# Cross-attention: one maximum over two query-major score banks, values copied by ScalarE, and another order of the step

## What was changed

Each maximum over a bank with b below 4 becomes, together with its neighbour's, one maximum over both `ps_s` banks, taken at the odd slot. The other work of TensorE moves behind odd slots. The query-major scores run at t-3 and the key-major ones at t-5, so one more tile is normalized in the first stage. The values are computed by eight products, by parity of the head, into `ps_b`, and ScalarE copies them; their bias goes through w_out into the bias of the output. The DMA order, the GpSimd order and the slots of the early expert products move along. The diff, cut to its core:

```diff
-AHEAD_STEPS = 4
-NORMED = (6, 7, 8, 11)
+AHEAD_STEPS = 5
+AHEAD_STACKS = 3
+NORMED = (6, 7, 8, 11, 12)
...
-    LAGS = 9
-    LATE = 4
+    LAGS = 8
+    EARLIER = 3
+    LATE = 5
...
-        def values(i, s, ps):
-            for pair in range(2):
-                m = pe.matmul(ps[:, pair * P:(pair + 1) * P], z[:, s, pair * P:(pair + 1) * P], c["w_v"][:], start=True, stop=True)
+        def values(i):
+            for kb in range(KB):
+                for g in range(2):
+                    m = pe.matmul(ps_b[64 * g:64 * g + 64, 64 * kb:64 * kb + 64].rearrange("p (x d) -> p x d", d=D2),
+                                  z[:, i % Z_SLOTS, 64 * kb:64 * kb + 64],
+                                  c["w_v"][:].rearrange("p (x g d) -> p g x d", g=2, d=D2)[:, g],
+                                  start=True, stop=True, skip_group_check=True)
             m.then_inc(v_done, 1)
...
# TensorE, between: the slot u and the tile of each part
-   u 0: w_ct(t-7)   u 2: gate(t-9)   u 2, 3: weighted(t-5, 1) in halves   u 3: onT(t-6)
-   u 4: zT3(t-8), turn_tops(t-3)   u 7: oq(t-5), w_out(t-6)
-   u 8, 9: weighted(t-4, 0) in halves   u 10: project(t)   u 11: values(t-2)
+   u 1: weighted(t-6, 1)   u 3: zT3(t-8), w_ct(t-7), turn_tops(t-4)   u 5: oq(t-6)
+   u 7: gate(t-8), weighted(t-5, 0), values(t-3)   u 9: onT(t-6), project(t)   u 11: w_out(t-6)
...
# ScalarE
+        def copy_values(i, s):
+            act.wait_ge(v_done, i + 1)
+            want(act, o_done, 2 * (i - 2))
+            for g in range(2):
+                r = slice(64 * g, 64 * g + 64)
+                m = nc.scalar.copy(v_bd[r, s, :, :, :, 16 * g:16 * g + D2].rearrange("p n h k d -> p k (n h) d"),
+                                   ps_b[r, 0:D].rearrange("p (k x d) -> p k x d", k=KB, d=D2))
+            m.then_inc(v_copied, 1)
...
# VectorE
-        def value_blocks(i, s, ps):
-            ...
         def maxima(i, s, u):
             n, b = u // BANKS, u % BANKS
+            if b < 4 and b % 2 == 0:
+                return
             dve.wait_ge(s_done, BOTH * i + u + 1)
...
             if b < 4:
-                dst, src = top[:, s, b % 2, n, b // 2, 1:3], ps_s[b % 2][:, 0:2 * W_IN].rearrange("p (u w) -> p u w", u=2)
+                dst, src = top[:, s, :, n, b // 2, 1:3], by_query[:, :, 0:2 * W_IN].rearrange("p g (u w) -> p g u w", u=2)
...
-            nc.vector.tensor_reduce(dst, src, AX.X, ALU.max).then_inc(max_done, 1)
+            nc.vector.tensor_reduce(dst, src, AX.X, ALU.max).then_inc(max_done, 2 if b < 4 else 1)
```

More of the change, by code:

```diff
@@ L453 @@
 EARLY_VALUES = 2
+BIASED = 14
 VALUED = (10, 11)
@@ L471 @@
 W_IN = 192
+Z_SLOTS = 4
 BANKS = 6
@@ L507, in ctx_attention @@
     rstd = sb("b_rstd", [P, SLOTS, 1])
-    z = sb("b_z", [P, SLOTS, D])
+    z = sb("b_z", [P, Z_SLOTS, D])
+    out_bias = sb("b_out_bias", [P, 1])
     split = sb("split", [P, SLOTS, 2, 3, D], BF16)
@@ L538, in ctx_attention @@
     v_done = sem("b_v_done")
+    bias_turned = sem("b_bias_turned")
+    bias_done = sem("b_bias_done")
     part0_done = sem("part0_done")
@@ L636, in first_parts, with second_parts @@
             spread_part(s, 1, 0)
-        def other_parts(i, s):
+        def second_parts(i, s):
             sp.wait_ge(part1_done, i + 1)
@@ L642, in other_parts, with third_parts @@
             spread_part(s, 1, 1)
+        def third_parts(i, s):
             sp.wait_ge(part2_done, i + 1)
@@ L681, in early @@
                     first_parts(i, i % SLOTS)
-                    other_parts(i, i % SLOTS)
-                if t == first + 4 and i < AHEAD_STEPS - 1:
+                    second_parts(i, i % SLOTS)
+                    third_parts(i, i % SLOTS)
+                if t == first + 4 and i < AHEAD_STACKS:
                     stack_half(i, i % SLOTS, 0)
@@ L690, in body @@
         def body(t, turn, s0):
[L691 to L696, removed]
+            new = live(t, 1) and t - 1 >= AHEAD_STEPS
+            i, s = t - 1, (s0 - 1) % SLOTS
             if t == AHEAD_STEPS:
                 sp.wait_ge(ones_stacked, 32)
[L699 to L710, removed]
+            if live(t, 3) and t - 3 >= AHEAD_STACKS:
+                stack_half(t - 3, (s0 - 3) % SLOTS, 1)
+            if new:
+                first_parts(i, s)
+            if live(t, 4):
+                write_tops(t - 4, (s0 - 4) % SLOTS)
+            if new:
+                second_parts(i, s)
+            if live(t, 2):
+                stack_half(t - 2, (s0 - 2) % SLOTS, 0)
+            if live(t, 4):
+                stack_tops(t - 4, (s0 - 4) % SLOTS)
+            if live(t, 5):
+                i5, s5 = t - 5, (s0 - 5) % SLOTS
+                want(sp, gated_done, i5 - 2)
+                sp.dma_start(enc[:, s5, :], n_tiles[i5]).then_inc(enc_loaded[s5], 16)
+            if new:
+                third_parts(i, s)
         return body, early
@@ L766, in body @@
         def body(t, turn, s0):
-            if live(t, 3):
-                part_tops(t - 3, (s0 - 3) % SLOTS)
+            if live(t, 4):
+                part_tops(t - 4, (s0 - 4) % SLOTS)
+            if live(t, 7):
+                i, s = t - 7, (s0 - 7) % SLOTS
+                pool.wait_ge(yr_done, i + 1)
+                pool.wait_ge(enc_loaded[s], 16 * (i // SLOTS + 1))
+                want(pool, f_done, i)
+                pool.tensor_tensor(gated[:], yr[:], enc[:, s, :], ALU.mult).then_inc(gated_done, 1)
+            if live(t, 0):
+                want(pool, v_done, t + 1 - Z_SLOTS)
+                deviations(t, s0)
+                pool.tensor_scalar(z[:, t % Z_SLOTS, :], xres[:, t, :], mv[:, s0, 0:1], rstd[:, s0, :], ALU.subtract, ALU.mult).then_inc(norm_done, 1)
             if live(t, 1) and t - 1 >= AHEAD_STEPS:
@@ L808, in score, with weighted @@
             return m
[L810 to L818, removed]
+        def weighted(i, s, n):
+            pe.wait_ge(v_copied, i + 1)
+            pe.wait_ge(exp_done, BOTH * i + BANKS * (n + 1))
+            want(pe, oT_copied, 2 * i + n)
+            for kb in (1, 3, 0, 2):
                 for hp in range(HP):
@@ L824, in weighted, with project @@
                                   start=(kb == 1), stop=(kb == 2), skip_group_check=True)
-            if half == 1:
-                m.then_inc(o_done, 1)
-        def project(i, s, ps):
+            m.then_inc(o_done, 1)
+        def project(i, ps):
             pe.wait_ge(norm_done, i + 1)
@@ L832, in project @@
             for qk in range(2):
-                m = pe.matmul(ps[:, qk * D:(qk + 1) * D], c["w_qk"][:, qk, :], z[:, s, :], start=True, stop=True)
+                m = pe.matmul(ps[:, qk * D:(qk + 1) * D], c["w_qk"][:, qk, :], z[:, i % Z_SLOTS, :], start=True, stop=True)
             m.then_inc(qk_done, 1)
-        def values(i, s, ps):
-            for pair in range(2):
-                m = pe.matmul(ps[:, pair * P:(pair + 1) * P], z[:, s, pair * P:(pair + 1) * P], c["w_v"][:], start=True, stop=True)
+        def values(i):
[5 more added lines that the diff above has]
+                                  start=True, stop=True, skip_group_check=True)
             m.then_inc(v_done, 1)
@@ L871, in early @@
                 if t == first + 1 and what == "project":
-                    project(i, i % SLOTS, ps_b)
+                    project(i, ps_b)
                 if t == first + 2 and what == "bank free":
@@ L876, in early @@
                 if t == first and what == "project":
-                    values(i, i % SLOTS, ps_b)
+                    values(i)
                 if t == first + 1 and what == "bank free":
                     pe.wait_ge(v_copied, i + 1)
+            if t == BIASED and what == "project":
+                pe.matmul(ps_b[:, 0:E], c["w_out"][:], c["b_v"][:], start=True, stop=True).then_inc(bias_turned, 1)
+            if t == BIASED + 1 and what == "bank free":
+                pe.wait_ge(bias_done, 1)
             if t == TURNED and what == "project":
@@ L891, in between @@
         def between(t, s0, u):
[L893 to L913, removed]
+            if u == 1 and live(t, 6):
+                want(pe, logits_copied, t - 8)
+                weighted(t - 6, (s0 - 6) % SLOTS, 1)
+            if u == 3 and live(t, 8):
                 i, s = t - 8, (s0 - 8) % SLOTS
@@ L917, in between @@
                 want(pe, rest_done, 2 * min(t, TILES))
-                want(pe, topT_copied, min(t - 3, TILES))
+                want(pe, topT_copied, min(t - 4, TILES))
                 for ch in range(2):
@@ L921, in between @@
                 m.then_inc(zT3_done, 1)
-            if u == 4 and live(t, 3):
-                i, s = t - 3, (s0 - 3) % SLOTS
+            if u == 3 and live(t, 7):
+                pe.wait_ge(gated_done, t - 7 + 1)
+                pe.matmul(ps_b[:, 0:D], c["w_ct"][:], gated[:], start=True, stop=True).then_inc(f_done, 1)
+            if u == 3 and live(t, 4):
                 want(pe, rest_done, 2 * min(t, TILES))
                 want(pe, zT3_copied, t - 8)
-                turn_tops(i, s, ps_a)
```

(147 more changed lines are left out.)

10 lines of the change are left out of this document (removed).

## The computation

```
x = x + attn(layernorm(x))
x = x + xattn(layernorm(x), ctx)
x = x + moe(layernorm(x))

def xattn(mask, encodings):           # mask: 32 x 64 x 256
    qkv = mask.transpose(0, 2, 1) @ w_in.T + b_in
    q, k, v = split(qkv)              # 8 heads of 8 channels
    scores = einsum('bqhd,bkhd->bhqk', q, k) / sqrt(8)
    attn = softmax(where(|q - k| <= 64, scores, lowest))
    o = einsum('bhqk,bkhd->bqhd', attn, v) @ w_out.T + b_out
    y = relu(o.transpose(0, 2, 1)) * encodings
    return einsum('nit,io->not', y, w_ct) + b_ct
```

## The kernel as it stood

| what | value |
|---|---|
| median of 3 runs | 479.23 us (478.1 to 479.78) |
| profiled execution, its own time | 475.84 us |
| its span | 473.9 us |
| PE busy (TensorE) | 413.5 us, 87% |
| DVE busy (VectorE) | 328.1 us, 69% |
| ACT busy (ScalarE) | 238.7 us, 50% |
| POOL busy (GpSimd) | 199.0 us, 42% |
| PE busy from 200 to 230 us | 25.50 of 30 us |
| PE busy from 370 to 400 us | 28.55 of 30 us |
| granted clock of TensorE, mean | 0.981 |

### Its profile

One profiled execution on the slowest core, in us unless ns is written; L12 is line 12 of the kernel. 1 busy time (PEld: TensorE's weight loads), 2 busy tenths in 40 slices (PEclk: granted clock), 3 DMA queues, 4 the chain that ended last, 5 costly groups with the idle time before them and its releaser, 6 DMA issues. The chain is left out here.

```text
span 473.9 us, 14837 instructions
## 1 busy us (share of the span) xinstructions
PE 413.5 (87%) x5986; PEld 268.3 (57%) x5986; DVE 328.1 (69%) x684; ACT 238.7 (50%) x536; POOL 199.0 (42%) x318
## 2 busy tenths in 40 slices
PE   3779999988999777778898999999899999989797
PEld 1335766755656555555565665666566555544476
DVE  1577988898788756777877778887778122448752
ACT  2236667555554426566656666665666554432300
POOL 6557778665655302344445545544533210240000
PEclk9889999999999989999999999999999999998899
DMA  5700025611000001544453344445440000000022
GB/s 170 265 13 24 14 63 161 191 45 55 26 0 3 10 1 55 154 140 128 143 148 116 116 139 142 133 135 154 123 121 22 8 24 2 0 1 1 0 90 89
DMA packets 45913, 38.23 MB, mean 81 GB/s; under 512 B 5270, under 2 KB 38934, under 8 KB 45846
## 3 DMA queue, kind: packets, MB, share of 16 engines
q1 hardware_dynamic: 45846, 37.29, 25.9%
HBM read 21.47 MB, written 15.73 MB: 78 GB/s over the span
## 5 line engine op out<-in xcount | busy, mean ns | idle before, releaser
L1113 DVE TENSOR_REDUCE b_top<-b_ps_s 128x2 f32<-128x384 f32 (+1 forms) x192 | 113.1, 598 | 41.0 <-PE b_ps_s L806 38.3
L1048 ACT ACTIVATE b_prob<-b_ps_t 128x384 f32<-128x384 f32 (+1 forms) x192 | 100.8, 540 | 75.4 <-PE b_ps_t L806 75.2
L806 PE MATMUL b_ps_t<-stack 51*64 51x128 bf16 (+1 forms) x1024 | 65.9, 229 | 0.0
L806 PE MATMUL b_ps_s<-stack 48*64 48x128 bf16 (+1 forms) x1024 | 64.0, 229 | 0.0
L798 PE MATMUL b_ps_s<-band_in,identb 64*64 64x256 bf16 x256 | 35.3, 289 | 22.8 <-DVE b_top L1113 18.8
L806 PEld LDWEIGHTS b_ps_t<-stack 51*64 51x64 bf16 x1024 | 49.4, 107 | 0.0
L822 PE MATMUL b_ps_o<-b_prob,b_v_bd 128*32 128x192 f32 (+1 forms) x1024 | 47.9, 305 | 0.0
L806 PEld LDWEIGHTS b_ps_s<-stack 48*64 48x64 bf16 x1024 | 47.1, 106 | 0.0
L798 PEld LDWEIGHTS b_ps_s<-band_in,identb 64*64 64x64 bf16 x256 | 13.3, 103 | 48.7 <-DVE b_top L1113 32.4
L798 PE MATMUL b_ps_t<-band_in,identb 64*64 64x256 bf16 x256 | 37.4, 290 | 3.0 <-DMA stack<-top_rows 1.6
L199 POOL TENSOR_TENSOR qk_cos<-qk,consts 128x512 f32<-128x512 f32 x16 | 24.1, 1508 | 27.5 <-DVE qk L416 25.2
(11 more groups left out here) (195 smaller groups left out, 956.9 us busy)
## 6 DMA issues: line engine op xcount, KB each, us to landing
stack<-qk_terms SPq DMA_DIRECT2D x128, 96.0 KB, 2.3
qk_terms<-split SPq DMA_DIRECT2D x32, 192.0 KB, 2.5
qk_terms<-split SPq DMA_DIRECT2D x32, 128.0 KB, 2.2
consts<-in_consts SPq DMA_DIRECT2D x4, 645.0 KB, 5.5
xres<-in_x SPq DMA_DIRECT2D x16, 128.0 KB, 2.3
qk_terms<-split SPq DMA_DIRECT2D x32, 64.0 KB, 1.8
enc<-in_ctx SPq DMA_DIRECT2D x16, 128.0 KB, 2.2
out<-x_out SPq DMA_DIRECT2D x8, 256.0 KB, 2.2
```

Of the source, the lines that this page charges most:

```text
L806: m = pe.matmul(ps[64 * x:64 * x + 64, col:col + w], left[r, s, at, 64 * kb:64 * kb + 64], right[r, s, at, tok:tok + w], start=False, stop ...
L1048: nc.scalar.activation(prob[:, n, START[b]:START[b] + COLS[b]], ps_t[u % 2][:, 0:COLS[b]], ACT.Exp, scale=float(D2) ** -0.5).then_inc(exp_ ...
L1113: nc.vector.tensor_reduce(dst, src, AX.X, ALU.max).then_inc(max_done, 1)
```

## On the chip

Slower: a run takes 0.65% more time than it did.

| | before | after |
|---|---|---|
| median | 479.23 us (475.91 to 480.26, 7 runs) | 482.43 us (480.82 to 483.66, 7 runs) |
| ratio to before | 1 | 1.0065, 95% interval 1.0034 to 1.0096 |
| profiled execution, its own time | 475.84 us | 483.25 us |
| span of that execution | 473.9 us | 481.4 us |
| mean granted clock in it | 0.981 | 0.961 |

The kernel became slower by 0.65%; 471.5 us had been forecast. The two profiled executions lie further apart than the medians, and their granted clocks differ, so the comparison goes by steps at full clock. A step is taken from the start of one product that writes `gated` on GpSimd to the start of the next; every step has one. First the kernel before, then the kernel after: window, its length, then the busy time of PE, PEld, DVE, ACT and POOL, and the clock.

The account below looks back on a forecast made before the run. TensorE was taken to bound the changed stage, mostly waiting for maxima; 0.9 us a step saved less 0.3 for values gave 0.6 in 14 steps, 8 us, so 471.5 us, with a range of 464 to 480.

Parts of the forecast that it names:

- TensorE is the bound, and what it lacks is mostly the wait for maxima: Changed stage: TensorE busy 27.3 of thirty us; masks wait 17.5 us for maxima, about 1.3 us of each step.
- a relieved VectorE as the cure: VectorE, each step: paired maxima save 0.5 us, value additions leaving it 1.15 us more; 0.9 us of TensorE's wait goes.
- 0.97 us had been estimated: VectorE: length of a paired maximum of 768 columns, from the slope between 552 ns for 384 and 692 for 512.
- The 0.5 us a step forecast for four pairs: VectorE, each step: a paired maximum saves 0.13 us against two single ones, so four pairs save 0.5 us.
- The other work of TensorE, now put behind every odd bank, covers it: TensorE behind odd banks: weighted values, transposes and projections cover the about 0.97 us maximum; only the step's end is thin.
- falling by 0.6: Each of 14 steps: 0.9 us of wait goes, less 0.3 for values, so 0.6 us gained, 8 us in all.
- The rival, half of each paired maximum left open, 489 us: Behind odd banks with too little work: 28 us open against 17.5 saved, about 489 us; slower by over 0.3%: chance 0.16.
- Values, +0.3 us a step on TensorE: TensorE, eight narrower value products: 0.71 us a step becomes 0.83, with weight loads perhaps 1.0; 0.3 us is charged.
- The ends of the stage, put at "nothing certain": First stage's extra normalized tile costs about what it saves later; the tail drains a step sooner, nothing certain.

## Afterwards

### Why the prediction was wrong

The gain stayed out because in the new order TensorE waits 1.70 us in a step for two maxima and a copy that stand behind other, waiting work on VectorE and ScalarE; with that order mended and nothing else changed the kernel took 466.45 us. The loss on top lies outside the middle steps: in the two profiles TensorE is idle for 11.93 us at the end of the stage, where it was for 4.70, and a part of the clock's stays open. The steps of the prediction, one by one:

**TensorE is the bound, and what it lacks is mostly the wait for maxima: right for the kernel before.** TensorE was busy 12.52 of 13.61 us of a step. It was wrong to take a relieved VectorE as the cure. VectorE fell from 10.82 to 9.07 us a step, with a paired maximum of 955 ns (0.97 us had been estimated), and the wait for maxima hardly moved: 17.5 us before, 15.0 us after. In the new order VectorE was not late because it was full, but because of what stood ahead of the maximum in its order.

Two statements of the Trainium skill, the page Perfetto Trace Analysis, section Optimizing Scalar/DVE Operations, bear on this. It gives a VectorE instruction on PSUM about 125 ns of overhead, and says that grouping can improve throughput if the engine is saturated. VectorE was not, at 10.82 of 13.61 us, and the saving was smaller here: a paired maximum is 149 ns shorter in the rows than two single ones (2 x 552 - 955), but with single maxima in the new order VectorE was busy only 0.18 us a step more, 45 ns a pair. The 0.5 us a step forecast for four pairs was too much by that measure. The page also says that where VectorE isn't saturated but causes bubbles on other engines, "breaking up instructions may allow work to be completed sooner"; the traces agree with that, since with the maxima broken up again the kernel took 471.86 us.

**"The other work of TensorE, now put behind every odd bank, covers it": this step failed, and it is the main cause.** The work was there; the maximum did not start when its banks were written. In the new order TensorE waits three times in a step. The mask of slot 2 waits 0.34 us for the first paired maximum, which stands behind two operations of 0.88 us together (what the bf16 parts of queries and keys leave over) that wait for ScalarE. The mask of slot 7 waits 0.62 us for the maximum of slot 5, which stands behind the residual sum. The product with w_out waits 0.74 us for the copy of its input, `onT`, that stands on ScalarE behind the exponential of slot 10. That is 1.70 us, more than the 1.09 us that TensorE lacked before, so the step went from 13.61 to 13.69 us instead of falling by 0.6; on the mean of ten it fell by 0.12 us.

The runs show it. With the copy of onT moved one slot up and two parts of VectorE's work (those two operations, and the residual sum with its statistics) put behind the maxima, nothing else, the step fell to 12.35 us, the mean of ten from 13.65 to 12.56 us, and the kernel took 466.45 us, 0.969 of the kernel before (no run moved the residual sum alone). With only the two operations moved behind the paired maximum it took 472.89 us, 0.984. With only the copy moved, the wait came back at slot 2 (0.34 to 0.80 us), the step fell by 0.13 us, and the kernel took 475.99 us, 0.990: so taking one wait away can leave the next one longer.

**The rival, half of each paired maximum left open, 489 us: right in kind, wrong in size and place.** The pairing does cost. Single maxima in the new order brought the ratio from 1.0065 to 0.9805, and in the mended order from 0.969 to 0.959, with VectorE busier both times. The first is mostly place: paired, the maximum of the first bank moves from ahead of the two operations to behind them. The second, 0.26 us a step (0.37 us on the mean of ten), is the pairing itself.

**Values, +0.3 us a step on TensorE: this term was mis-sized, it is nothing.** The four value passes of the kernel before kept TensorE busy for 0.71 us of a step, and the sixteen narrower ones that replace them for 0.69 us (window, its length, PE and PEld; the kernel before, then the kernel after):

```profile
281.16:294.77 13.61, 0.71 (x4) 0.52 (x4) 1.00 0.46 135
275.66:289.35 13.69, 0.69 (x16) 0.55 (x16) 1.00 0.37 108
```

That TensorE is busy 11.86 us a step instead of 12.52 comes from elsewhere. The weighted values take 2.59 us instead of 3.00; what makes the rest was not separated. On ScalarE the copies took 370 ns each, as estimated, and cost nothing that shows: with them handed to VectorE, the kernel took 483.97 us, and the wait for onT stayed at 0.75 us.

**The ends of the stage, put at "nothing certain": they lost.** The middle steps explain that no gain came, but not the loss of 3.2 us, since ten of them together were no longer than before (136.49 and 137.67 us). At the end of the stage TensorE was idle for 11.93 us instead of 4.70. Of that, these are the two largest waits (total, times, longest); before, the wait for maxima made 0.4 us there and that for onT did not show.

```profile
PE b_ps_b L971 <- ACT onT L1109: 5.1, 5, 1.8
PE b_ps_s L812 <- DVE b_top L1137: 2.6, 4, 0.8
```

Even in the mended order with single maxima TensorE was idle for 8.3 us there; no run took this end apart.

The clock has a part that stays open. In the profile of the changed kernel it is half (1.2 of 2.4 GHz) from about 178.4 to 188.6 us, at the hand-over between the stages, and again for 3.4 us each near 344 and 371 us; in the profile of the kernel before it is half for 3.4 us at the hand-over, and full from there to the end of the stage. From 175 to 180 us TensorE was busy for 2.65 of 5 us in the changed kernel, and for 2.44 in the kernel before, where the clock stayed full, so that stretch does not tell the two apart. Runs of the kernel before at a mean clock of 0.961, on the chip of the experiments, took 483.3 and 483.7 us, and the changed kernel at that clock 483.3 to 483.7 us. Whether the change lowers the clock, and by what, the runs here don't separate.

### What to carry to other kernels

Before an engine is relieved, look at what stands ahead of the awaited instruction in that engine's own order, and at what that in turn waits for; an engine with a third of its time idle can still be late at the one point that counts. Two short reductions let the first buffer go while the second is being written, and here they were worth one point even in the mended order, so merge them only where the saved overhead is on the path. After a large reorder, read the idle rows of one steady step on the bounding engine: three rows named what moving three groups of instructions gave back, 1.34 us a step (1.09 us on the mean of ten).

### What the runs showed that was not expected

A VectorE that was lightened by 1.75 us a step and a TensorE lightened by 0.66 us gave a step that was 0.08 us longer. The drain at the end of the stage, which the forecast had put at nothing, left TensorE idle for 7.2 us more. The mean granted clock differed from run to run of one kernel, and the time with it: the changed kernel took 480.82 us at 0.968 and 483.66 us at 0.961, and the kernel before 477.39 us at 0.978 and 483.69 us at 0.961. So 0.65% is no larger than the spread of times that goes with the clock, and a step at full clock is the better measure of a change in one stage.
